# Statistics pass of a graph layer: order of the first loads, GpSimd's share of the sums, where the norms are written, and when two batches are projected

### Which function is being tuned?

```python
def reference(x, adj, bias, gumbel):
    h = jnp.maximum(_layernorm(x, axis=-1), 0.0)       # over the 1024 nodes
    xp = jnp.transpose(h, (2, 0, 1))
    x_avg = xp.mean(axis=1)                            # over the 64 batches
    x_norm = x_avg / jnp.maximum(jnp.linalg.norm(x_avg, axis=-1, keepdims=True), 1e-12)
    sim_flat = ((x_norm @ x_norm.T + 1.0) * 0.5).reshape(-1)
    a = (sim_flat + gumbel[:, 0] > 1.0 - sim_flat + gumbel[:, 1]).reshape(n, n)
    ...                                                # symmetric mask, common neighbours, degrees
    xw = jnp.einsum('nbt,to->nbo', xp, adj)
    out = jnp.einsum('sd,sbt->dbt', Wn, xw) + bias     # Wn: 1024 x 1024, from a
    return x + jnp.transpose(out, (1, 2, 0))
```

### Which lines change?

- The weight is loaded first, then batch 0 and batch 1 of the first group one by one, then the other pairs, and the bias column last; VectorE begins on batch 0 alone. L1049 stays as it is.
- TensorE adds batches 0, 1 and 2 of a group, GpSimd adds batch 3, one group later than before: after it has computed the scales of the next group.
- Scale and shift go straight into the table `norms`; the small tile `affine` and its copy are gone.
- ScalarE takes the next group's root one batch sooner, and VectorE the reciprocal half a batch sooner.
- The last group's Newton step runs on VectorE.
- The four kept groups are loaded in another order, so that batches 0 and 1 are in the last group. They are projected after the sums have ended, between the steps of the norms, and no longer inside the pass; the loads of gumbel don't wait for them any more.

```diff
...
+        w_full = keep("w_full", [P, P])
...
-        affine = keep("affine", [P, 2, 2, G])
...
+        def group_kept(k):
+
+            return (k + 1) % RING
...
+            sp.dma_start(w_in[:], weight).then_inc(params_in, 16)
+            sp.dma_start(x1[:, 0, 0:1], x_btn[:, ds(KEPT, 1), :]).then_inc(x_first_in, 16)
+            sp.dma_start(x1[:, 0, 1:2], x_btn[:, ds(KEPT + 1, 1), :]).then_inc(x1_in[0][0], 16)
             for k in range(RING):
...
-                    load_pair(KEPT + k * G + 2 * pair, k, pair)
-                if k == 0:
-                    sp.dma_start(w_in[:], weight).then_inc(params_in, 16)
-                    sp.dma_start(bias_sb[:], bias_col).then_inc(params_in, 16)
+                    if k or pair:
+                        load_pair(KEPT + k * G + 2 * pair, k, pair)
...
+            sp.dma_start(bias_sb[:], bias_col).then_inc(params_in, 16)
             def load_group(j, k, first_batch):
                 g = (j - 1) * RING + k
                 for pair in range(2):
 
                     sp.wait_ge(pair_summed[pair], g + 1)
-                    if pair == 0:
+                    if pair:
                         sp.wait_ge(share_summed, g + 1)
                     load_pair(first_batch + 2 * pair, k, pair)
...
-                load_group(STEPS - 1, k, k * G)
+                load_group(STEPS - 1, k, group_kept(k) * G)
             for c in range(S):
                 if c >= 2:
 
                     done = B // G - RING + (c - 2) // 2 + 1
                     sp.wait_ge(pair_summed[c % 2], done)
-                    if c % 2 == 0:
+                    if c % 2 == (0 if c // 2 == RING - 1 else 1):
                         sp.wait_ge(share_summed, done)
-                    if c == 2:
-                        sp.wait_ge(y_done, 2)
...
-            def normalise(j, k):
+            def moments(j, k):
 
                 g = j * RING + k
                 mean, var = (mean_var[:, k % 2, :, n] for n in range(2))
-                scale, shift = (affine[:, k % 2, n] for n in range(2))
                 pool.wait_ge(mean_var_ready, (g + 1) * G)
                 pool.tensor_tensor(var_eps[:], var, c_eps[:], ALU.add).then_inc(var_eps_ready, 1)
+                if not isinstance(g, int) or g:
+                    pool.wait_ge(affine_ready, g)
                 pool.tensor_tensor(neg_mean[:], mean, c_neg[:], ALU.mult).then_inc(newton_step, 1)
                 pool.wait_ge(var_eps_ready, g + 1)
                 pool.tensor_tensor(var_half[:], var_eps[:], c_half[:], ALU.mult).then_inc(newton_step, 1)
 
+            def normalise(j, k, group):
+
+                g = j * RING + k
+                scale, shift = (norms[:, ds(group, 1), n] for n in range(2))
+                moments(j, k)
                 pool.wait_ge(inv0_ready, g + 1)
                 pool.tensor_tensor(newton_a[:], inv0[:], inv0[:], ALU.mult).then_inc(newton_step, 1)
                 pool.wait_ge(newton_step, 6 * g + 3)
@@ -443,30 +453,27 @@
                 pool.wait_ge(newton_step, 6 * g + 4)
                 pool.tensor_tensor(newton_c[:], c_three[:], newton_b[:], ALU.subtract).then_inc(newton_step, 1)
                 pool.wait_ge(newton_step, 6 * g + 5)
-                pool.tensor_tensor(scale, newton_c[:], inv0[:], ALU.mult).then_inc(newton_step, 1)
+                pool.tensor_tensor(scale, newton_c[:].unsqueeze(1), inv0[:].unsqueeze(1), ALU.mult).then_inc(newton_step, 1)
                 pool.wait_ge(newton_step, 6 * g + 6)
-                pool.tensor_tensor(shift, neg_mean[:], scale, ALU.mult).then_inc(affine_ready, 1)
-
-            def note(g, group, parity):
-
-                pool.wait_ge(affine_ready, g + 1)
-                pool.tensor_copy(norms[:, ds(group, 1)], affine[:, parity:parity + 1]).then_inc(norms_ready, 1)
-
-            def sum_first(j, k):
-
-                pool.wait_ge(h1_ready, (j * RING + k) * G + 1)
-                pool.tensor_tensor(share[:], share[:], x1[:, k, 0], ALU.add).then_inc(share_summed, 1)
-
-            with pool.Fori(0, STEPS - 1) as j:
+                pool.tensor_tensor(shift, neg_mean[:].unsqueeze(1), scale, ALU.mult).then_inc(affine_ready, 1)
+
+            def sum_last(g, k):
+
+                pool.wait_ge(h1_ready, g * G + G)
+                pool.tensor_tensor(share[:], share[:], x1[:, k, G - 1], ALU.add).then_inc(share_summed, 1)
+
+            for k in range(RING):
+                normalise(0, k, k + RING)
+                if k:
+                    sum_last(k - 1, k - 1)
+            with pool.Fori(1, STEPS - 1) as j:
                 for k in range(RING):
-                    normalise(j, k)
-                    note(j * RING + k, j * RING + (k + RING), k % 2)
-                    sum_first(j, k)
-            for k in range(RING):
-                normalise(STEPS - 1, k)
-                note((STEPS - 1) * RING + k, k, k % 2)
-                if k < RING - 2:
-                    sum_first(STEPS - 1, k)
+                    normalise(j, k, j * RING + (k + RING))
+                    sum_last(j * RING + (k - 1), (k - 1) % RING)
+            for k in range(RING - 1):
+                normalise(STEPS - 1, k, group_kept(k))
+                sum_last((STEPS - 1) * RING + (k - 1), (k - 1) % RING)
+            moments(STEPS - 1, RING - 1)
...
             def h1(g, k, q):
 
-                act.activation(x1[:, k, q], x1[:, k, q], ACT.Relu, scale=affine[:, k % 2, 0, q:q + 1],
-                               bias=affine[:, k % 2, 1, q:q + 1]).then_inc(h1_ready, 1)
-
-            def h1_group(j, k):
+                scale, shift = (norms[:, ds(g, 1), n, q:q + 1] for n in range(2))
+                act.activation(x1[:, k, q], x1[:, k, q], ACT.Relu, scale=scale, bias=shift).then_inc(h1_ready, 1)
+
+            def h1_group(j, k, group):
                 g = j * RING + k
                 act.wait_ge(affine_ready, g + 1)
                 for q in range(G):
-                    if q == G - 1:
+                    if q == G - 2:
                         stdev_of(g + 1)
-                    h1(g, k, q)
+                    h1(group, k, q)
 
             stdev_of(0)
             with act.Fori(0, STEPS - 1) as j:
                 for k in range(RING):
-                    h1_group(j, k)
+                    h1_group(j, k, j * RING + (k + RING))
             for k in range(RING - 1):
-                h1_group(STEPS - 1, k)
-                if k:
-                    act.wait_ge(y_done, k)
-                    act.copy(first_y[k - 1][:], ps[:, 1 + k]).then_inc(first_y_ready, 1)
+                h1_group(STEPS - 1, k, group_kept(k))
             act.wait_ge(affine_ready, B // G)
-            for q in (1, 2):
-                h1(B // G - 1, RING - 1, q)
-
+            for q in (0, 1):
+                h1(group_kept(RING - 1), RING - 1, q)
+
+            def keep_y(b):
+
+                act.wait_ge(y_done, b + 1)
+                act.copy(first_y[b][:], ps[:, 2 + b]).then_inc(first_y_ready, 1)
...
+            keep_y(0)
             act.wait_ge(guess_ready, 1)
             act.activation(guess_sq[0:S], guess[0:S], ACT.Square).then_inc(guess_sq_ready, 1)
+            keep_y(1)
...
-                    if q % 2 == 0:
+                    if first and q == 0:
+                        dve.wait_ge(x_first_in, 16)
+                    elif first and q == 1 or q % 2 == 0:
                         dve.wait_ge(x1_in[k][q // 2], 16 * (j + 1))
                     dve.bn_stats(halves[:, k % 2, q, 0], x1[:, k, q, 0:H]).then_inc(halves_ready, 1)
+                    if q == 0 and not first:
+                        invert(g - 1)
                     if q:
 
                         dve.wait_ge(halves_ready, (g * G + q) * 2)
                     dve.bn_stats(halves[:, k % 2, q, 1], x1[:, k, q, H:N]).then_inc(halves_ready, 1)
                     if q:
                         dve.bn_aggr(mean_var[:, k % 2, q - 1], halves[:, k % 2, q - 1]).then_inc(mean_var_ready, 1)
-                    if q == 0 and not first:
...
-            invert(B // G - 1)
+            last = B // G - 1
+            invert(last)
+            scale, shift = (norms[:, group_kept(RING - 1), n] for n in range(2))
+            dve.wait_ge(inv0_ready, last + 1)
+            dve.tensor_tensor(newton_a[:], inv0[:], inv0[:], ALU.mult).then_inc(last_step, 1)
+            dve.wait_ge(last_step, 1)
+            dve.wait_ge(newton_step, 6 * last + 2)
+            dve.tensor_tensor(newton_b[:], newton_a[:], var_half[:], ALU.mult).then_inc(last_step, 1)
+            dve.wait_ge(last_step, 2)
+            dve.tensor_tensor(newton_c[:], c_three[:], newton_b[:], ALU.subtract).then_inc(last_step, 1)
+            dve.wait_ge(last_step, 3)
+            dve.tensor_tensor(scale, newton_c[:], inv0[:], ALU.mult).then_inc(last_step, 1)
+            dve.wait_ge(last_step, 4)
+            dve.tensor_tensor(shift, neg_mean[:], scale, ALU.mult).then_inc(affine_ready, 1)
             dve.wait_ge(h1_ready, B - 2 * G + 1)
             dve.wait_ge(share_summed, B // G - 2)
```

(50 more changed lines are left out.)

### Where does the old version spend its time?

The page is one execution under the profiler, slowest core; times in us unless marked ns, Lnnn a source line. Parts: engine busy times, 40 slices in busy tenths (PEclk is TensorE's granted clock), DMA queues, the critical chain, the costliest instruction groups (busy, mean ns, idle before and its releaser), DMA issues.

```text
span 855.4 us, 14006 instructions
## 1 busy us (share of the span) xinstructions
PE 813.1 (95%) x4690; PEld 417.9 (49%) x4694; DVE 698.9 (82%) x1001; ACT 445.1 (52%) x590; POOL 245.4 (29%) x247
## 2 busy tenths in 40 slices
PE   2999978978999999999999999999999999999997
PEld 0433545443555555555555555555555555555553
DVE  4999857998888888888888888888888888888885
ACT  2888826974444444444444444444444444444440
POOL 2776662001222222222222222222222222222220
PEclk7899999999999999999999999999999999999999
DMA  9799790001222233323222222222222222222212
GB/s 354 275 397 363 288 409 28 1 25 49 100 100 99 100 107 112 107 104 109 105 99 101 99 99 99 99 100 100 99 99 100 99 100 100 99 100 99 99 50 98
DMA packets 28936, 110.50 MB, mean 129 GB/s; under 512 B 2888, under 2 KB 3024, under 8 KB 27856
## 3 DMA queue, kind: packets, MB, share of 16 engines
q1 hardware_dynamic: 28880, 109.66, 35.1%
HBM read 76.09 MB, written 33.56 MB: 128 GB/s over the span
## 4 chain that ended last, share of the span: by engine, by line
PE 76%; issue 12%; POOL 6%; DMA 3%; DVE 1%; ACT 1%; POOLq 0%; SPq 0%; DVEq 0%; ACTq 0%
PE ps L1181 65%; PE ps L1161 3%; PE ps L1162 3%; PE ps L1163 3%; POOL share L458 3%; PE ps L1053 2%; DMA x<-in_x_dram 2%; DMA bias_sb<-in_L_gnn_bias_dram 1%; POOL h_lo L484 1%; PE ps L1071 0%; POOL affine L446 0%; POOL affine L448 0%; DVE result L962 0%; POOL newton_c L444 0%; POOL newton_b L442 0%
## 5 line engine op out<-in xcount | busy, mean ns | idle before, releaser
L1181 PE MATMUL ps<-right,left 128*128 128x512 f16 x2688 | 591.5, 379 | 6.2 <-ACT u L590 2.1
L1181 PEld LDWEIGHTS ps<-right,left 128*128 128x128 f16 x2688 | 259.7, 98 | 311.2 <-ACT u L596 2.6
L484 POOL TENSOR_TENSOR h_lo<-h,h_hi 128x1024 f16<-128x1024 f32 x62 | 165.5, 2670 | 531.9 <-ACT h_hi L555 531.9
L578 ACT CAST left<-z 128x512 f16<-128x512 f32 x217 | 125.9, 618 | 191.0 <-DVE z L919 108.7
L937 DVE TENSOR_TENSOR left<-z,left 128x512 f16<-128x512 f32 x217 | 143.6, 686 | 21.7 <-ACT left L578 21.7
L962 DVE SCALAR_TENSOR_TENSOR result<-result,bias_sb,x 128x1024 f32<-128x1024 f32 (+1 forms) x65 | 138.2, 2127 | 0.1
L551 ACT ACTIVATE h<-x,norms 128x1024 f32<-128x1024 f32 x62 | 76.9, 1241 | 97.9 <-POOL h_lo L484 94.2
L1053 PE MATMUL ps<-x,ident 128*128 128x512 f32 x188 | 85.8, 610 | 13.7 <-ACT x L508 13.5
L1161 PE MATMUL ps<-w_hi,h_hi 128*128 128x128 f16 x496 | 87.4, 220 | 3.4 <-issue 3.1
L1163 PE MATMUL ps<-w_hi,h_lo 128*128 128x128 f16 x496 | 87.4, 221 | 0.0
L1162 PE MATMUL ps<-w_lo,h_hi 128*128 128x128 f16 x496 | 87.4, 221 | 0.0
(11 more groups left out here) (142 smaller groups left out, 550.5 us busy)
## 6 DMA issues: line engine op xcount, KB each, us to landing
x<-in_x_dram SPq DMA_DIRECT2D x32, 1024.0 KB, 7.1
x<-in_x_dram SPq DMA_DIRECT2D x64, 512.0 KB, 4.0
out_dram<-result SPq DMA_DIRECT2D x63, 512.0 KB, 2.9
x<-in_L_gnn_gumbel_dram SPq DMA_DIRECT2D x6, 1024.0 KB, 10.2
pairs<-in_L_gnn_gumbel_dram SPq DMA_DIRECT2D x2, 1024.0 KB, 10.8
dinv_row<-dinv_dram SPq DMA_DIRECT2D x1, 512.0 KB, 3.6
out_dram<-result SPq DMA_DIRECT2D x2, 256.0 KB, 2.3
w_in<-in_adj_dram SPq DMA_DIRECT2D x1, 64.0 KB, 6.6
```

The costliest lines, as they stand in the source:

```text
L484: pool.tensor_tensor(h_lo[:, parity], h[:], h_hi[:, parity], ALU.subtract).then_inc(h_lo_ready, 1)
L578: act.copy(left[:, parity, k, 0], z[:, of]).then_inc(left_hi_ready, 1)
L1181: mm = pe.matmul(bank(BANK[k]), left[:, parity, k, left_part, i * P:i * P + P], right[:, right_half, i, RIGHT[k]], start=(k in OPENS and n ...
```

### How long did it take before?

| | |
|---|---|
| time, median of 3 runs | 856.79 us (856.74 to 860.64) |
| the profiled execution | 857.2 us, its span 855.4 us |
| busy, share of the span | PE 95%, DVE 82%, ACT 52%, POOL 29% |
| busy tenths in 40 slices, PE | 2999978978999999999999999999999999999997 |
| the same, DVE | 4999857998888888888888888888888888888885 |
| the same, POOL | 2776662001222222222222222222222222222220 |
| the same, DMA | 9799790001222233323222222222222222222212 |

### Did it help?

New time over old: 1.0095, so slower.

The changed kernel takes 866.4 us (median of 4 runs, 865.79 to 869.12) against 857.47 us for the kernel before in the same series. The ratio is 1.0095, with a 95% interval of 1.0077 to 1.0113: slower, by 8.9 us of the medians. Forecast were 862.6 us, in a range of 859.5 to 865.5.

A forecast was written before the change was run, and what follows sets the result against it. GpSimd was taken to pace the first pass before, VectorE after, with TensorE closing it. A start 15.5 us later, less the faster pass, put the total +5.8 us later, the rest unchanged: 862.6 us against 856.79, range 859.5 to 865.5.

The forecast's parts named there:

- The held bias: Start of the first pass: bias behind all eight loads lands near 24.6 us, statistics begin near 27.6, 15.5 us later.
- The pace of the pass: First pass, per group: GpSimd sets 5.73 us before; after, it needs some 4.5 and VectorE limits at about 5.25.
- The length of the statistics: VectorE's statistics in the first pass: 16 groups at 5.25 us each.
- TensorE closes the pass: End of first pass: first sum 8.7 us after statistics start, 81 us of sums, 2 us for clock, ending at 119.3.
- the lower clock: TensorE's sums in the first pass: some 2 us lost because TensorE is clocked lower.
- small stalls: Between TensorE's last sum and the total: 0.6 us, so the total starts near 119.9 us.
- Nothing lost after the total: Behind the first pass: what follows keeps its length; kept projections fit into waits, noise and gumbel have time to spare.
- The strongest way to the other side: Start: bias not held behind large loads, statistics some 4 us sooner, about 842 us; faster by over 0.5% had chance 0.07.

### Why was the prediction wrong in its size and right in its direction?

The main cause: in the changed kernel TensorE still waits for both parameter loads before it transposes the weight, and the bias, now issued behind eight megabytes, lands at 25.35 us instead of 9.07. VectorE waits for that transpose, so the first statistics begin at 28.48 us instead of 12.06. With the bias loaded right behind the weight the kernel takes 847.74 us, with the bias last on a semaphore of its own 847.77 us, both almost 19 us under the 866.4 us of the change as it was made (the weight itself had landed near 2.7 us); with the bias moved last in the kernel before and nothing else, 874.17 us against 858.47. The change without this wait would have been 1.3% faster; with it, it is 0.95% slower.

- **The held bias (forecast +15.5 us at the start): right in kind, 0.9 us too small.** The forecast let 8.4 MB pass at 415 GB/s from 3 us on, which is 20.2 us and ends at 23.2, and put the landing at 24.6; the 1.4 us between the two have no source in it. Measured was 25.35. The DMA engines didn't keep to 415 GB/s: from 5 to 10 us they moved 337. Two of the other kernels, which issue the same first loads, moved 392 and 377 there, and their bias landed at 23.8 and 24.8 us, so this landing differs by up to 1.6 us from one execution to another. The Trainium skill, DMA: Bandwidth & Descriptors, section "Queues, rings and completion order", says that each DMA engine consumes a ring's descriptors in ring order. The landing at 25.35 us, behind all eight megabytes, agrees.
- **The pace of the pass (forecast: GpSimd sets it before, VectorE after, at 5.25 us a group): right in the number, incomplete in the reason.** Measured were 5.26 us in most groups, and VectorE's statistics waited only 0.8 us in the whole pass. But before the change GpSimd did not work through: its sums waited 14.0 us for ScalarE in the pass, nearly 1 us in each group, so the pace of 5.73 us was that of a loop of GpSimd and ScalarE and not of GpSimd's work alone. The forecast gave the gain to the later sum and to the dropped copy. With the root and the reciprocal put back and the late sum kept, a group took 5.65 us; with the sum put back and the early root kept, 6.27. Only the two together open the loop between the engines. The copy stayed dropped in both of these kernels, so what it gave is open.
- **The length of the statistics (forecast 16 x 5.25 = 84.0 us): 0.9 us too small.** It took 84.90 us, since three groups took 5.49 to 5.69 us. VectorE stood idle ahead of them for 0.39 us, waiting for a load, and for 0.21 and 0.19 us at the turns of its loop over the groups, where the trace names no other engine.
- **TensorE closes the pass (forecast: its first sum 8.7 us behind the first statistics, 81 us of sums back to back and 2 us for the lower clock, then 0.6 us of small stalls): right that it closes, 2 us too small in the sums.** This is the largest miss, and the step that failed. The first sum came 8.9 us behind the first statistics. From there, at 37.42 us, to the end of the last sum at 122.43 it was 85.0 us and not 83. The forecast had TensorE behind ScalarE all through the pass. Instead it caught up and stood idle for 0.97 us before 113.43, waiting for ScalarE; another microsecond lies in small gaps between the sums. Then five batches were still to be added, 9.00 us, though ScalarE had written them all by 118.6. Small stalls behind that were 0.1 us. Seen from VectorE, the last statistics to the total took 9.14 us, 2.4 less than before and not roughly 4.
- **Nothing lost after the total: right.** From there to the end of the span it was 740.9 us against 741.3. The kept projections lay in waits of the norms.
- **The strongest way to the other side (bias not held, about 842 us): not what happened.** When the hold was taken away by an edit, the gain on the kernel before was 10.7 us (847.74 against 858.47) and not about 15. The statistics began at 8.89 us, 3.2 earlier than before and not 4, since TensorE is zeroing its banks until 6 us and the transpose and scaling of the weight take nearly 3 us more. From there to the total 8.1 us were gained and not 11, and 0.9 us were lost behind it (these three from the profiled executions).

Added up at the total: 0.9 us at the start, 0.2 to the first sum and 2.0 in the sums, less 0.5 of stalls that didn't come, are the 2.6 us between the forecast +5.8 and the measured +8.44. They took the time out of the range.

### What carries over to other kernels?

When a load is moved back in a queue, look up every wait that counts it, and not only those of the engine that reads its bytes: a semaphore shared by two loads makes the reader of the first wait for the second. Here it cost almost 19 us for 512 bytes that VectorE first reads at 216.7 us. Give each load in flight its own semaphore. And where three engines hand small results around in a loop, follow the loop once around with durations before crediting one edit: the early root without the late sum made the group slower (6.27 us against 5.73), the late sum without the early root hardly faster (5.65), and both together took 8% off it (5.26).

### What did the runs show of the hardware that wasn't expected?

The first sums of TensorE ran at half pace after an idle stretch, in the changed kernel with a granted clock that doesn't show it. Windows early in the sums of the kernel before and of the changed one (stretch, length, busy by engine, PE clock, DMA share, GB/s; a count in brackets includes passes that only reach into the window):

```profile
24.00:26.00 2.00, 2.00 (x4) 0.73 (x3) 1.95 (x6) 1.49 (x3) 1.27 (x7) 0.50 0.00 0
```

```profile
39.00:41.00 2.00, 2.00 (x4) 0.68 (x3) 2.00 (x6) 1.66 (x3) 1.35 (x8) 1.00 0.00 0
```

The matmuls of the sums in an early and a later stretch (durations in ns: min/median/max, first and last start), before:

```profile
L1053 PE MATMUL ps<-x,ident x5: 944/1061/1222, 22.4 to 25.9; 128*128 128x512 f32 x5
...
L1053 PE MATMUL ps<-x,ident x13: 592/593/593, 27.6 to 32.7; 128*128 128x512 f32 x13
```

and in the changed kernel:

```profile
L1078 PE MATMUL ps<-x,ident x5: 657/1061/1221, 37.4 to 41.0; 128*128 128x512 f32 x5
...
L1078 PE MATMUL ps<-x,ident x10: 592/592/592, 42.8 to 46.6; 128*128 128x512 f32 x10
```

In both kernels the first five passes start 0.9 us apart (3.5 / 4 and 3.6 / 4) and the later ones 0.42 us apart (5.1 / 12 and 3.8 / 9). TensorE had done nothing for 11.1 us before them in the one and for 9.7 us in the other. The granted clock of the early windows was 0.50 (1.2 GHz) before and 1.00 (2.4 GHz) after. The chain of the changed kernel has 44 passes in 20.98 us, where 44 x 0.43 are 18.9: the 2 us that the forecast had put down to the lower clock were lost, with the clock column at 1.00. The Trainium skill, TensorE: Matmul & The Clock Gate, section "Seeing it yourself", warns that clock records in traces have been found unreliable. The starts of the passes, which are the same in both kernels, agree with that.

SyncE's issue of loads can stall. In the changed kernel's timeline the seven loads of a megabyte and then the bias, and the longest of the seven issues from the chain of waits:

```profile
2.13 7.97 SPq L343 DMA_DIRECT2D x<-in_x_dram  x7
...
10.14 2.29 SPq L352 DMA_DIRECT2D bias_sb<-in_L_gnn_bias_dram  x1
```

```profile
5.84 4.25 SPq L343
```

Most of these issues took 0.4 to 0.5 us, but the last of the seven took 4.25 us, which put the bias at 10.14 us. In the kernel with the bias last on a semaphore of its own one issue took about as long (4.19 us) and the time was that of the kernel with the bias second, so the stall did no harm where nobody waited for the bias. Whether it made the bias land later where TensorE waited for it is not shown: in the kernel before with only the bias moved last, it was issued at 5.95 us and landed at 24.06.
